# Decay attention with the scores computed twice

## What was changed

Scores go into one bank pair d_S, one step ahead, and once the scan of the step before has read it. Difference, exponential and scan stay in that bank pair. TensorE computes the same scores a second time into another pair, d_R, for the multiplication by the decay, which VectorE now does two bodies later instead of one. The filler matmuls are gone. The scan is split in two, q and k are kept for three groups instead of two, the turning back of the attention result uses d_O instead of d_T, and bodies are reordered on all four engines.

```diff
-    KEEP_V, KEEP_P, KEEP_T = 3, 3, 8
-    WARM = 4
+    KEEP_Q, KEEP_V, KEEP_P, KEEP_T = 3, 3, 3, 8
...
-        bS = [m_.ps(f"d_S{u}", [P, 2, 512]) for u in range(2)]
+        bS, bR = [m_.ps(f"d_{name}", [P, 2, 512]) for name in ("S", "R")]
...
             @block.tensor
-                def scores(K):
+                def scores(K, bank, made):
...
-                    if step_there(K):
-                        scores(K)
-                        if quad_there((K - 6) // 2):
-                            pe.wait_ge(Q["attT_kept"], (K - 6) // 2 + 1)
-                        for _ in range(WARM):
-                            nc.tensor.matmul(bO[:], ident_b[:], fill[:], start=True, stop=True)
                     if step_there(K - 3):
                         turn(K - 3, 0)
...
+                    if step_there(K + 1):
+                        if (K + 1) % PAIRS == 0:
+                            pe.wait_ge(G["q_kept"], 2 * ((K + 1) // PAIRS + 1))
+                            pe.wait_ge(G["k_kept"], (K + 1) // PAIRS + 1)
+                        if K >= 0:
+                            pe.wait_ge(U["scanned"], K + 1)
+                        scores(K + 1, bS, "scored")
                     if K % 2 and quad_there(i):
                         values(i)
                     if step_there(K - 3):
                         turn(K - 3, 1)
+                    if step_there(K - 1):
+                        if K - 1 >= 1:
+                            pe.wait_ge(U["weighed"], K - 1)
+                        scores(K - 1, bR, "rescored")
...
                         for b in range(GB):
                             cols = slice(b * P, (b + 1) * P)
-                            last = nc.tensor.transpose(bT[:, cols], attT[:, cols], ident[:])
+                            last = nc.tensor.transpose(bO[:, cols], attT[:, cols], ident[:])
...
             @block.scalar
+                    if step_there(K - 3):
+                        keep_turned(K - 3, 0)
+                    if step_there(K):
+                        act.wait_ge(U["shifted"], 2 * (K + 1))
+                        nc.scalar.activation(bS[:, :, 0:SEG], bS[:, :, 0:SEG], ACT.Exp).then_inc(U["exped"], 1)
                     if step_there(K - 1):
                         u = (K - 1) % 2
                         act.wait_ge(U["scaled"], K)
                         nc.scalar.activation(decay[u][:], decay[u][:], ACT.Ln, bias=1e-18).then_inc(U["log_done"], 1)
                         act.wait_ge(U["log_done"], K)
                         nc.scalar.activation(decay[u][:], decay[u][:], ACT.Exp, scale=0.5).then_inc(U["root_done"], 1)
-                    if step_there(K):
-                        act.wait_ge(U["shifted"], 2 * (K + 1))
-                        nc.scalar.activation(ex[K % 2][:], ex[K % 2][:], ACT.Exp).then_inc(U["exped"], 1)
...
             @block.vector
-                        nc.vector.tensor_tensor(long(ex[u]), long(bS[u]), wide(mx[u], 1, P), ALU.subtract)\
+                        nc.vector.tensor_tensor(long(bS), long(bS), wide(mx[u], 1, P), ALU.subtract)\
                             .then_inc(U["shifted"], 1)
...
+                    if step_there(K - 2):
+                        u, w = K % 2, (K - 2) % KEEP_P
+                        dve.wait_ge(U["decay_made"], K - 1)
+                        dve.wait_ge(U["rescored"], K - 1)
+                        if K - 2 >= KEEP_P:
+                            dve.wait_ge(U["turned"], 2 * (K - 1 - KEEP_P))
+                        nc.vector.scalar_tensor_tensor(p2[w][:], decay[u][:], 1e-5, bR[:, :, 0:SEG],
+                                                       ALU.max, ALU.mult).then_inc(U["weighed"], 1)
                     if step_there(K):
                         u = K % 2
                         dve.wait_ge(U["exped"], K + 1)
                         if K >= 2:
                             dve.wait_ge(U["placed"], K - 1)
-                        nc.vector.tensor_tensor_scan(later[u][:, 1:1 + 2 * SEG], cont[:],
-                                                     ex[u][:].rearrange("p e s -> p (e s)"), 0.0, ALU.mult, ALU.add)\
-                            .then_inc(U["scanned"], 1)
+                        for e in range(2):
+                            last = nc.vector.tensor_tensor_scan(later[u][:, 1 + e * SEG:1 + (e + 1) * SEG], cont[:],
+                                                                bS[:, e, 0:SEG], 0.0, ALU.mult, ALU.add)
+                        last.then_inc(U["scanned"], 1)
```

More of the change, by code:

```diff
@@ L1290, in phase_decay_attention @@
         pos, posg = m_.sb("d_pos", [P, SEG]), m_.sb("d_posg", [P, NH, SEG])
-        cont = m_.sb("d_cont", [P, 2 * SEG])
+        cont = m_.sb("d_cont", [P, SEG])
         hide_f, hide = m_.sb("d_hide_f", [P, SEG]), m_.sb("d_hide", [P, SEG], BF16)
-        ident_b, fill = m_.sb("d_ident_b", [P, P], BF16), m_.sb("d_fill", [P, 512], BF16)
+        ident_b = m_.sb("d_ident_b", [P, P], BF16)
         notfirst, half = m_.sb("d_notfirst", [P, 1]), m_.sb("d_half", [P, 2])
@@ L1301, in phase_decay_attention @@
         hT, hTr = m_.sb("d_hT", [P, 2 * P]), m_.sb("d_hTr", [P, SEG])
-        qT = [m_.sb(f"d_qT{u}", [P, 2, 4 * P]) for u in range(2)]
-        kT = [m_.sb(f"d_kT{u}", [P, 2, 2 * P]) for u in range(2)]
+        qT = [m_.sb(f"d_qT{u}", [P, 2, 4 * P]) for u in range(KEEP_Q)]
+        kT = [m_.sb(f"d_kT{u}", [P, 2, 2 * P]) for u in range(KEEP_Q)]
         v = [m_.sb(f"d_v{u}", [P, 6, NH, STRIP]) for u in range(KEEP_V)]
@@ L1306, in phase_decay_attention @@
         rtot = [m_.sb(f"d_rtot{u}", [P, 2, 2, 2]) for u in range(2)]
-        ex, decay = [[m_.sb(f"d_{name}{u}", [P, 2, SEG]) for u in range(2)] for name in ("ex", "decay")]
+        decay = [m_.sb(f"d_decay{u}", [P, 2, SEG]) for u in range(2)]
         later = [m_.sb(f"d_later{u}", [P, 1 + 2 * SEG]) for u in range(2)]
@@ L1320, in phase_decay_attention @@
         U = {name: m_.sem(f"d_{name}") for name in
-             ("scored", "max_made", "shifted", "exped", "scanned", "inv_total", "placed", "scaled", "log_done",
+             ("scored", "rescored", "max_made", "shifted", "exped", "scanned", "inv_total", "placed", "scaled", "log_done",
               "root_done", "decay_made", "weighed", "max2_made", "shifted2", "exped2", "turned", "pT_kept")}
@@ L1331, in phase_decay_attention @@
         LOADS = 18
-        READY = 15
+        READY = 14
         FIRST, LAST = -16, NQ + 8
@@ L1376, in _ @@
                         u = (K - 1) % 2
+                        h = 2 * ((K - 1) % PAIRS)
+                        pool.wait_ge(U["scanned"], K)
+                        if K - 1 >= 2:
+                            pool.wait_ge(U["weighed"], K - 2)
+                        pool.tensor_tensor(decay[u][:], later[u][:, 0:2 * SEG].rearrange("p (e s) -> p e s", e=2),
+                                           posg[:, h:h + 2, :], ALU.mult).then_inc(U["placed"], 1)
                         pool.wait_ge(U["inv_total"], 2 * K)
@@ L1381, in _ @@
                             .then_inc(U["scaled"], 1)
[L1382 to L1387, removed]
                     if j == 0:
@@ L1421, in _ @@
                             pool.tensor_tensor(xn[:], hc[:], over(rstd[:], D), ALU.mult).then_inc(G["xn_made"], 1)
-                    if step_there(K):
[L1423 to L1429, removed]
+                    if step_there(K - 2):
+                        u, w = K % 2, (K - 2) % KEEP_P
+                        pool.wait_ge(U["max2_made"], 2 * (K - 1))
+                        pool.tensor_tensor(long(p2[w]), long(p2[w]), wide(mx2[u], 1, P), ALU.subtract)
+                        pool.tensor_tensor(short(p2[w]), short(p2[w]), wide(mx2[u], 0, HALF), ALU.subtract)\
+                            .then_inc(U["shifted2"], 1)
             @block.tensor
@@ L1439, in _ @@
                 pe.wait_ge(ready, READY)
-                def scores(K):
+                def scores(K, bank, made):
                     m, j = K // PAIRS, K % PAIRS
[L1443 to L1448, removed]
+                    s, c = m % KEEP_Q, j // 2
                     for e in range(2):
-                        nc.tensor.matmul(bS[u][:, e, 0:SEG], ident_b[:], hide[:], start=True, stop=False)
+                        nc.tensor.matmul(bank[:, e, 0:SEG], ident_b[:], hide[:], start=True, stop=False)
                     for g, S in ((0, 1), (1, 1), (0, 0), (1, 0)):
@@ L1455, in scores @@
                             r = slice(STRIP * (j % 2 * 2 + e), STRIP * (j % 2 * 2 + e) + 2 * HD)
-                            last = nc.tensor.matmul(bS[u][:, e, cols],
+                            last = nc.tensor.matmul(bank[:, e, cols],
                                                     qT[s][r, c, (2 * g + S) * P:(2 * g + S + 1) * P],
                                                     kT[s][r, c, keys], start=False, stop=(g == 1 and S == 0))
-                    last.then_inc(U["scored"], 1)
+                    last.then_inc(U[made], 1)
                 def turn(K, e):
@@ L1465, in turn @@
```

(47 more changed lines are left out.)

## What the kernel has to compute

```python
scores = jnp.einsum('bhqd,bhkd->bhqk', q, k) / jnp.sqrt(jnp.float32(dk))
mask = jnp.tril(jnp.ones((s, s), bool))
p_ = jax.nn.softmax(jnp.where(mask, scores, -1e+32), axis=-1) * mask
distcum = jnp.cumsum(p_, axis=-1)
disttotal = p_.sum(-1, keepdims=True)
idx = jnp.arange(s)
pos = jnp.abs(idx[:, None] - idx[None, :]).astype(jnp.float32)
dist = jax.lax.stop_gradient(jnp.sqrt(jnp.clip((disttotal - distcum) * pos, 0.0)))
gamma = -jax.nn.softplus(gammas)[None]
total_effect = jnp.clip(jnp.exp(dist * gamma), 1e-05, 100000.0)
scores = jnp.where(mask, scores * total_effect, -1e+32)
p = jax.nn.softmax(scores, axis=-1)
p = p.at[:, :, 0, :].set(0.0)
out = jnp.einsum('bhqk,bhkd->bhqd', p, v)
```

## Baseline

| | before |
|---|---|
| median of 3 runs, us | 3263.74 |
| profiled execution, us | 3249.19 |
| its span, us | 3247.4 |
| decay stage (first to last instruction on d_decay), us from the start | 1833.1 to 3035.5 |
| TensorE matmul busy, us (share of the span) | 2760.1 (85%) |
| VectorE busy | 1959.3 (60%) |
| ScalarE busy | 1511.6 (47%) |
| GpSimd busy | 1258.0 (39%) |
| mean granted TensorE clock | 0.854 |

### One profiled run, no edit

One profiled execution on the slowest core, in us unless ns is written; L12 is line 12 of the kernel. 1 busy time (PEld: TensorE's weight loads), 2 busy tenths in 40 slices (PEclk: granted clock), 3 DMA queues, 4 the chain that ended last, 5 costly groups with the idle time before them and its releaser, 6 DMA issues. The chain is left out here.

```text
span 3247.4 us, 60046 instructions
## 1 busy us (share of the span) xinstructions
PE 2760.1 (85%) x21812; PEld 1899.8 (59%) x21812; DVE 1959.3 (60%) x3888; ACT 1511.6 (47%) x2961; POOL 1258.0 (39%) x1551
## 2 busy tenths in 40 slices
PE   6999599993999999999998688888887888887476
PEld 5887477772555555555554456655555555555365
DVE  3895477775444454445444566667667667767624
ACT  1342366663323332333232365566667666666442
POOL 5561244443100000000000365556657566656371
PEclk9996799996999999999998676678779778768587
DMA  1110000000000000000000000000000000000002
GB/s 41 36 42 8 7 2 2 2 2 25 1 1 0 0 0 0 0 0 0 0 0 21 1 1 1 1 1 1 1 1 2 1 1 1 1 1 1 4 1 52
DMA packets 31576, 21.60 MB, mean 7 GB/s; under 512 B 24553, under 2 KB 28649, under 8 KB 31364
## 3 DMA queue, kind: packets, MB, share of 16 engines
q0 software_dynamic: 6144, 9.84, 1.2%
q1 hardware_dynamic: 25220, 8.94, 1.2%
HBM read 14.58 MB, written 4.19 MB: 6 GB/s over the span
## 5 line engine op out<-in xcount | busy, mean ns | idle before, releaser
L1245 DVE TENSOR_TENSOR prod<-c_h,act 128x512 f32<-128x512 f32 x352 | 243.5, 692 | 480.6 <-PE c_h L1097 438.7
L1177 ACT ACTIVATE act<-c_h 128x512 f32<-128x512 f32 x352 | 210.2, 597 | 655.8 <-PE c_h L1097 655.8
L1428 POOL TENSOR_TENSOR d_decay<-d_later,d_posg 128x768 f32<-128x768 f32 x128 | 232.7, 1818 | 440.6 <-DVE d_later L1827 440.6
L1124 PE MATMUL c_out<-e_w,hid 128*128 128x64 f32 x2816 | 388.7, 281 | 0.1
L1124 PEld LDWEIGHTS c_out<-e_w,hid 128*128 128x128 f32 x2816 | 340.6, 191 | 79.5 <-issue 79.3
L1071 POOL TENSOR_TENSOR x_rest<-flatT,x_hm 64x512 f32<-64x512 bf16 (+1 forms) x33 | 38.2, 1156 | 748.6 <-ACT x_hm L1157 724.7
L1469 PE MATMUL d_T<-ident,d_p 128*128 128x128 f32 x768 | 165.5, 336 | 188.8 <-ACT d_pT L1603 105.8
L1827 DVE TENSOR_TENSOR_SCAN d_later<-d_cont,d_ex 128x768 f32<-128x768 f32 x128 | 225.2, 1759 | 74.6 <-ACT d_ex L1621 74.6
L1097 PE MATMUL c_h<-x_hm,e_w_hh 128*128 128x512 bf16 x704 | 267.5, 380 | 0.9 <-ACT wT L1170 0.9
L1097 PE MATMUL c_h<-x_hm,e_w_mm 128*128 128x512 bf16 x704 | 267.4, 380 | 0.0
L1097 PE MATMUL c_h<-x_hl,e_w_lh 128*128 128x512 bf16 x704 | 267.3, 380 | 0.0
(11 more groups left out here) (356 smaller groups left out, 6275.7 us busy)
## 6 DMA issues: line engine op xcount, KB each, us to landing
out_h<-g_Y SPq DMA_DIRECT2D x8, 512.0 KB, 4.0
rows<-in_table,idx POOLq DMA_INDIRECT x128
e_w<-in_e_w SPq DMA_DIRECT2D x2, 704.0 KB
d_cont<-in_d_cont SPq DMA_DIRECT2D x1, 384.0 KB
e_w<-in_e_w SPq DMA_DIRECT2D x1, 352.0 KB
d_conv<-in_d_conv SPq DMA_DIRECT2D x1, 320.0 KB
d_wqk<-in_d_wqk SPq DMA_DIRECT2D x1, 256.0 KB
d_pos<-in_d_pos SPq DMA_DIRECT2D x1, 192.0 KB
```

What stands on the lines that cost most here:

```text
L1124: last = nc.tensor.matmul(bo[:, b * D:(b + 1) * D], hid[u][:, b * P:(b + 1) * P], w2[:, c, :], start=(c == 0 and b == 0), stop=(c == NCH - ...
L1177: nc.scalar.activation(act1[u][:], b1[u][:], ACT.Silu).then_inc(S["activated"], 1)
L1245: nc.vector.tensor_tensor(prod[u][:], b3[u][:], act1[u][:], ALU.mult).then_inc(S["multiplied"], 1)
L1428: pool.tensor_tensor(decay[u][:], later[u][:, 0:2 * SEG].rearrange("p (e s) -> p e s", e=2), posg[:, h:h + 2, :], ALU.mult).then_inc(U["pl ...
```

## Measured

New time over old: 1.1519, so slower.

The changed kernel takes 3752.09 us (median of 10 runs, 3724.72 to 3799.48) against 3258.05 us before (median of 10): a ratio of 1.1519, with an interval of 1.1461 to 1.1576. The change costs 494 us, 3.9 us for each of the 128 steps. The profiled execution has a span of 3747.2 us, 500 us more than before, and nearly all of that lies in the decay stage: there the first instruction on d_decay starts at 1850.4 us and the last at 3540.0 us, 1690 us where it was 1202 us.

A forecast was written before the change was run, and what follows sets the result against it. The prediction took a new TensorE loop in the decay stage as the bound: 8.7 us work plus 2.3 us wait, 11.0, less hidden work some 10.5 us a step; 1.1 x 128 = 140 us more gave 3405 us, range 3290 to 3530.

The forecast's parts named there:

- the new loop: Decay stage: TensorE's whole body, then waiting 3.1 us for copy, exponential and scan before next scores; 2.3 us a step average.
- TensorE's work, 8.7 us a step: Decay stage: TensorE's busy time, 7.9 us a step before, minus 1.3 us fillers, plus 2.1 us second scoring and masking.
- a way to the other side: Decay stage: full TensorE clock, work about a quarter less, loop 8.8 us, kernel 3185 us; faster by over 2%: chance 0.16.
- The discount: Decay stage: values projection and idle weight loads hide part of the 11.0 us step, leaving some 10.5 us.
- The old loop: Decay stage before: scores, maximum, subtraction, scan, weighing, which frees the bank pair; 9.4 us a step, VectorE waiting 165 us.

## Looking back

### Why the prediction was wrong

The prediction said slower, 3405 us with a range of 3290 to 3530 us; measured were 3752 us. The direction and the mechanism of the new loop were right; the size was not, above all because the prediction kept TensorE's clock where it was.

**The main cause.** TensorE runs the decay stage at a clock of 0.58 instead of 0.76 of its higher level, while the change puts its whole instruction stream of a step into the loop that sets the end. What shows it: with ScalarE's exponential moved ahead of its copy the kernel took 3667 us at a clock of 0.57; with eight matmuls of constants a step added to that, in three steps of four, and nothing else changed, it took 3359 us at 0.86, and the matmuls that are used took 7.4 instead of 10.8 us a step. Of the 494 us lost, 394 us came back in this way, 85 us of them by the order alone, with the second scoring still in place. In the kernel before, removing the four filler matmuls of each step and nothing else cost 110 us, and the clock fell from 0.76 to 0.63. So the removal of the fillers, counted as a saving of 1.3 us a step, took part of the clock away; how much of the fall to 0.58 is due to it and how much to the new waits was not separated.

**The new loop: right.** The prediction said that ScalarE copies a turned tile before it exponentiates the new scores, so that TensorE waits for copy, exponential and scan, 3.1 us, before the next scores, and 2.3 us on average. The trace of the changed kernel shows single waits of 3.12 us and an average of 2.1 us a step.

**TensorE's work, 8.7 us a step: the step that failed.** The prediction took 7.9 us a step before, less 1.3 us of fillers, plus 2.1 us of second scoring, all from durations of the kernel before, at that kernel's clock of 0.74 to 0.76. Measured were 10.3 us a step, at 0.58: 1.6 us more, or 205 us over 128 steps. That the list of work was complete is borne out by the kernel with the exponential moved and fillers added, whose used matmuls, the same ones, took 7.4 us at 0.86: 8.7 us near 0.75 lies between the two. The 2048 score matmuls of a scoring were counted at 176.0 us; at the lower clock the first took 225.5 us and the second 219.6 us. The prediction treated the fillers' removal as 1.3 us saved in a stage whose clock is not always high; it named the clock only as a way to the other side, upwards, and never as a way down. The trace of the kernel before already held both prices, 1.97 us for the sixteen score matmuls in one step and 1.11 us in the next:

```profile
2406.42 1.97 PE L1456 MATMUL d_S<-d_kT,d_qT 16*128 16x128 f32 x16
...
2419.25 1.11 PE L1456 MATMUL d_S<-d_kT,d_qT 16*128 16x128 f32 x16
```

**What was left out of the waits.** TensorE also waits for ScalarE's second exponential, that of the second softmax, before it turns a tile, 0.9 us a step; the prediction's sum has no such wait.

**The discount.** Work of 8.7 us and a wait of 2.3 us gave 11.0 us, and 0.5 us was taken off for work that would be hidden. At most 0.2 us of that came, since the wait for the scan was 2.1 us. From 10.5 us, 1.6 us of work at the lower clock, 0.7 us more idle time (3.0 against 2.3 us) and the 0.5 us of discount lead to the 13.3 us measured. That is 2.8 us, or 358 us over 128 steps, and 3405 + 358 = 3763 us is within 0.3% of the measured time; since busy and idle time always make up the step, this is bookkeeping of one stretch and no further evidence.

**The old loop.** The prediction described the kernel before as a loop in which VectorE's weighing frees the bank pair for later scores. In the trace of that kernel TensorE hardly waits for it. From 2000 to 2900 us it waits for the bank d_T, until ScalarE has copied a turned tile or VectorE has read the turned attention result (d_y):

```profile
PE d_T L1469 <- ACT d_pT L1603: 78.9, 53, 2.1
PE d_T L1469 <- DVE d_y L1808: 61.6, 48, 1.7
PE d_S L1450 <- DVE d_p L1841: 6.8, 7, 1.0
```

So freeing the scores from the weighing had little to win: 6.8 us of matmul waits in 95 steps, and 14.1 us of waits of weight loads.

**Rivals.** That the work of VectorE and ScalarE, now in PSUM and with the scan split, is slower explains little, by the traces after and before: two half scans of 0.941 us against one scan of 1.759 us, the subtraction of 512 columns 0.690 against 0.681 us, the exponential 0.803 against 0.838 us. That is about 0.1 us a step, 13 us in all. That the second scoring alone is the cause was ruled out: without it the kernel still took 3513 us (one execution), at a clock of 0.61.

The Trainium skill says in "TensorE: Matmul & The Clock Gate", section "What's actually happening": "the default state is throttled, and activity releases the throttle." The added matmuls that raised the clock from 0.57 to 0.86 agree with it.

**What stays open.** What activity the clock follows is not settled. TensorE was busy 85% of the stretch with the exponential first, at 0.57, and 83% in the kernel before, at 0.76; and with fillers and the exponential first, leaving out the second scoring took the clock from 0.86 to 0.62 and the time from 3359 to 3442 us. Busy time in the profile does not tell the clock. That at 0.77 the kernel with both edits needs 10.5 us a step, while the kernel before needs 9.5 us at 0.76, leaves about 1 us a step, 128 us, that the second scoring, the added fillers, the single bank pair and the new waits cost together at like clock; they were not separated.

### What to carry to other kernels

Before matmuls that nobody reads are removed, look at the granted clock of the stage: if it lies between the levels, they may be paying for themselves, and every duration of TensorE taken from the old trace holds only at the old clock. When an engine that works in order gets a wait whose end depends on its own last instruction, the whole body becomes the loop; move the critical instruction of the other engine ahead of the one that waits for that body, and keep TensorE supplied in what remains. Here the costs that act through the clock did not add up: undo such costs together as well as one at a time before calling a sum complete.

### What the runs showed of the hardware that was not expected

Less work gave more time, twice: 3370 us without the fillers against 3260 us, and 3442 us without the second scoring against 3359 us with it, with clocks of 0.63 against 0.76 and 0.62 against 0.86. Within one execution the same order of work took 9.3 us a step at a clock of 0.94 and 10.5 us at 0.77, the highest and the lowest clock of four stretches of 200 us. And a stage can stay near the lower level without any long wait: with ScalarE's exponential moved ahead of its copy the longest wait of TensorE's matmuls in the 900 us was 2.0 us, they were busy for 85% of the stretch, and the clock was 0.57.
